# A graph layer with a mixture of experts on one core: normalising x ahead of the edges, moving the zeros back in the queue, and gathering four packs ahead into DRAM

## The edit

x is loaded ahead of the edge arrays and normalised first (VectorE the even windows, GpSimd the odd ones, ScalarE none); the edge work of VectorE comes after the pruning of W, beside the h matmuls. The zeros of the slot inputs are written after the overflow records and the put-by packs. The overflow gather comes after two packs. The first 24 packs use 12 places in turn instead of the first 12 only; packs 20 to 23 are gathered ahead of all others, stored in DRAM, and loaded back by SyncE when their places are free. The groups are 12, 11, 10, 9, 7 windows instead of 12, 12, 10, 9, 6; a group's scatter comes 8, 5, 5, 5, 4 slots after its last pack instead of 4, and its expert tiles 2 slots after the scatter, as before. In a slot of VectorE the sum and the scale of a window, and on ScalarE the square root, move behind the expert work.

```diff
 EXTRA = 5
+EARLY = 24
+SPILL = (20, 21, 22, 23)
 NS = 12
 NREC, NLOCKB, NX, NXG, NXO, NXR, NW1 = 8, 4, 4, 16, 3, 4, 3
-GROUPS = (12, 12, 10, 9, 6)
-SCATTER_LAG = 4
-FFN_LAG = 6
+GROUPS = (12, 11, 10, 9, 7)
+SCATTER_LAGS = (8, 5, 5, 5, 4)
+FFN_LAG = 2
 FFN_RATES = (2, 2, 2, 3, 3)
...
     for g in range(len(GROUPS)):
-        slot = max(slot, last_pack[g] + FFN_LAG)
+        slot = max(slot, last_pack[g] + SCATTER_LAGS[g] + FFN_LAG)
         begin_at.append(slot)
...
         combine_in.setdefault(combine_at[w], []).append(w)
-    scatter_in = {last_pack[g] + SCATTER_LAG: g for g in range(len(GROUPS))}
+    scatter_in = {last_pack[g] + SCATTER_LAGS[g]: g for g in range(len(GROUPS))}
+    spill_dram = nc.dram_tensor("put_by", (len(SPILL) * P, PSIZE), F32).ap()
     h_dram = nc.dram_tensor("h_rows", (WINDOWS * P, HROW), F32).ap()
...
         places += [big[:, q * PSIZE:(q + 1) * PSIZE].rearrange("p (u d) -> p u d", u=UN) for q in range(EXTRA)]
-        place_of, turn_of, before_in = [], [], []
...
+        place_of, landed, before_in = [], [], []
+        count_of = [0] * RINGED
+        for n in range(len(SPILL)):
+            count_of[RINGED - len(SPILL) + n] += 16 * UN
         for i in range(PACKS):
-            q = i if i < PERM + EXTRA else (i - PERM - EXTRA) % PERM
+            q = i % RINGED if i < EARLY else (i - EARLY) % PERM
             earlier = [j for j in range(i) if place_of[j] == q]
             place_of.append(q)
-            turn_of.append(len(earlier) + 1)
+            count_of[q] += 0 if i in SPILL else 16 * UN
+            landed.append(count_of[q])
             before_in.append(earlier[-1] if earlier else None)
...
+                for q in range(QUADS):
+                    for w in quad_windows(q):
+                        if w % 2 == 1:
+                            pool.wait_ge(scale1, q + 1)
+                            if q >= 2:
+                                pool.wait_ge(turned1, q - 1)
+                            g.tensor_scalar(xn[:, q % 2, w % QUAD, :], xin[:, w, :], mv[:, w, 0:1], rstd[:, w:w + 1],
+                                            ALU.subtract, ALU.mult).then_inc(xn_pool, 1)
                 pool.wait_ge(edges_in, 9 * 16)
...
-                for q in range(QUADS):
-                    for w in quad_windows(q):
-                        if w % QUAD == 3:
-                            pool.wait_ge(scale1, q + 1)
-                            if q >= 2:
-                                pool.wait_ge(turned1, q - 1)
-                            g.tensor_scalar(xn[:, q % 2, 3, :], xin[:, w, :], mv[:, w, 0:1], rstd[:, w:w + 1],
-                                            ALU.subtract, ALU.mult).then_inc(xn_pool, 1)
+                def gather_rows(q, records, half):
+                    idx = records.bitcast(I32)
+                    for u in range(UN):
+                        g.indirect_dma_start(places[q][:, u, :], None, h_dram,
+                                             bass.IndirectOffsetOnAxis(ap=idx[:, half * UN + u, 0:1], axis=0)
+                                             ).then_inc(gathered[q], 16)
+                def gather_ahead(n):
+                    if n % 2 == 0:
+                        pool.wait_ge(spill_rec, 16 * (len(SPILL) // 2))
+                    gather_rows(RINGED - len(SPILL) + n, recs_spill[:, n // 2, :, :], n % 2)
...
                         pool.wait_ge(messages_up, UN * (before_in[i] + 1))
-                    idx = recs[:, w % NREC, :, :].bitcast(I32)
-                    for u in range(UN):
-                        c = (i % 2) * UN + u
-                        g.indirect_dma_start(places[q][:, u, :], None, h_dram,
-                                             bass.IndirectOffsetOnAxis(ap=idx[:, c, 0:1], axis=0)
-                                             ).then_inc(gathered[q], 16)
-                def gather_over(r):
+                    elif q >= RINGED - len(SPILL):
+                        pool.wait_ge(spilled, 16 * len(SPILL))
+                    gather_rows(q, recs[:, w % NREC, :, :], i % 2)
+                def gather_over(r, first):
                     pool.wait_ge(over_rec, (r + 1) * 16)
-                    pool.wait_ge(over_gate, r + 1)
-                    g.tensor_tensor(pool_gate[:, :], zeros[:, 0:1], zeros[:, 1:2], ALU.add).then_inc(over_gate, 1)
+                    if not first:
+                        pool.wait_ge(over_gate, r)
+                        g.tensor_tensor(pool_gate[:, :], zeros[:, 0:1], zeros[:, 1:2], ALU.add).then_inc(over_gate, 1)
                     g.indirect_dma_start(G_o[:, :], None, h_dram,
...
                 pool.sem_inc(over_gate, 1)
-                gather_over(0)
+                pool.wait_ge(over_ready, 1)
+                pool.wait_ge(lock_up, 1)
+                for n in range(len(SPILL)):
+                    gather_ahead(n)
                 for i in range(SLOTS):
-                    if i < PACKS:
+                    if i < PACKS and i not in SPILL:
                         gather_pack(i)
-                    if i == PERM + EXTRA - 1:
+                    if i == 1:
+                        gather_over(0, True)
+                    if i == RINGED - 1:
                         pool.wait_ge(over_ready, 1)
...
                         with pool.Fori(0, rounds) as r:
-                            gather_over(r + 1)
+                            gather_over(r + 1, False)
                     if i in scatter_in:
...
                 sp.wait_ge(cleared, 1)
+                for q in range(0, QUADS, 2):
+                    load_quad(sp, q)
+                sp.wait_ge(cleared, 3)
                 for a, dram in enumerate((dst, src, edge_weight)):
...
                                  ).then_inc(edges_in, 16)
-                sp.wait_ge(cleared, 3)
                 sp.dma_start(lock_i[0:LPART, :], node_lock.rearrange("(p e) -> p e", e=LROW)).then_inc(lock_in, 16)
-                for q in range(0, QUADS, 2):
-                    load_quad(sp, q)
                 chunks = EXPERTS * HC
...
+                sp.wait_ge(consts, 1)
+                sp.dma_start(xb_dram[0:N, :], x).then_inc(x_copied, 16)
+                sp.dma_start(xb_dram[N:WINDOWS * P, :], zeros[0:WINDOWS * P - N, :]).then_inc(x_copied, 16)
                 sp.wait_ge(rec_parts, 1)
...
                 sp.dma_start(rec_dram[0:EPAD, :].rearrange("(p e) c -> p e c", p=P), rec[:, :, :]).then_inc(rec_out, 16)
-                sp.wait_ge(consts, 1)
                 sp.dma_start(rec_dram[EPAD:EPAD + SPAN, :].rearrange("(p e) c -> p e c", p=P), sentinel[:, :, :]
                              ).then_inc(rec_out, 16)
-                sp.dma_start(xb_dram[0:N, :], x).then_inc(x_copied, 16)
-                sp.dma_start(xb_dram[N:WINDOWS * P, :], zeros[0:WINDOWS * P - N, :]).then_inc(x_copied, 16)
-                sp.wait_ge(lock_kept, 1)
-                sp.dma_start(lock_dram, lockhist[0:WINDOWS, :]).then_inc(lock_out, 16)
                 bases = [None]
...
+                def store_h(t):
+                    sp.wait_ge(h_norm, t + 1)
+                    sp.dma_start(h_dram[t * HGROUP * P:(t + 1) * HGROUP * P, :].rearrange("(w p) d -> p w d", p=P),
+                                 hrow[:, t % 2]).then_inc(h_out[t % 2], 16)
+                for t in range(HGROUPS - 3):
+                    store_h(t)
                 sp.wait_ge(base_ready, 1)
                 sp.wait_ge(rec_out, 32)
-                sp.wait_ge(lock_out, 16)
+                for n in range(len(SPILL) // 2):
+                    at = value(sp, base_i[0:1, SPILL[2 * n] // 2:SPILL[2 * n] // 2 + 1], E)
+                    sp.dma_start(recs_spill[:, n, :, :],
+                                 rec_dram[bass.ds(at[0] if isinstance(at, (list, tuple)) else at, SPAN), :]
+                                 .rearrange("(p e) c -> p e c", p=P)).then_inc(spill_rec, 16)
                 for w in range(NREC - 1):
                     load_records(w)
+                for t in range(HGROUPS - 3, HGROUPS):
+                    store_h(t)
+                sp.wait_ge(lock_kept, 1)
+                sp.dma_start(lock_dram, lockhist[0:WINDOWS, :]).then_inc(lock_out, 16)
+                sp.wait_ge(lock_out, 16)
                 for w in range(3):
                     load_lock(w)
-                for s in range(HGROUPS):
-                    sp.wait_ge(h_norm, s + 1)
-                    sp.dma_start(h_dram[s * HGROUP * P:(s + 1) * HGROUP * P, :].rearrange("(w p) d -> p w d", p=P),
-                                 hrow[:, s % 2]).then_inc(h_out[s % 2], 16)
-                for g in range(len(GROUPS)):
-                    sp.dma_start(xs_dram[g].rearrange("(a p) d -> p a d", p=P),
-                                 zeros[:, :].unsqueeze(1).to_broadcast([P, tiles_of[g], D])).then_inc(zeroed, 16)
...
                 load_over(0, True)
+                for n in range(len(SPILL)):
+                    q = RINGED - len(SPILL) + n
+                    sp.wait_ge(gathered[q], 16 * UN)
```

(61 more changed lines are left out.)

## The computation

```python
def _L0_gnn_ref(x, edge_index, edge_weight, node_lock, W, b):   # 6250 nodes, 106250 edges sorted by dst, D = 256
    norm_node_in = jnp.linalg.norm(x, axis=0)
    norm_all_in = jnp.linalg.norm(norm_node_in) / f_in
    thr_wi = THR_W * norm_all_in / norm_node_in
    W_pruned = jnp.where(jnp.abs(W) < thr_wi[None, :], 0.0, W)
    W_eff = jnp.where(norm_all_in > 1e-08, W_pruned, W)
    h = x @ W_eff.T
    src, dst = (edge_index[0], edge_index[1])
    locked = jnp.zeros((n,), dtype=bool).at[node_lock].set(True)
    lock = locked[dst] | (src == dst)
    msg = edge_weight[:, None] * h[src]
    norm_feat_msg = jnp.linalg.norm(msg, axis=1)
    norm_all_msg = jnp.sum(norm_feat_msg) / msg.shape[0]
    mask0 = (norm_feat_msg < THR_A * norm_all_msg) & ~lock
    msg = jnp.where(mask0[:, None], 0.0, msg)
    return jax.ops.segment_sum(msg, dst, num_segments=n) + b
...
x = x + _L0_gnn_ref(_layernorm(x), ...)
x = x + _L0_ffn_ref(_layernorm(x), ...)   # 8 experts, the best 2 of each row, 256 -> 512 (gelu) -> 256
```

## The kernel as it stood

| | before |
|---|---|
| median of the times | 1843.29 us (1841.91 to 1847.72) |
| the profiled execution, its time and its span | 1842.6 us, 1840.9 us |
| busy, PE / VectorE / ScalarE / GpSimd | 74% / 50% / 39% / 59% of the span |
| mean granted TensorE clock | 0.817 of full speed |
| mean DMA rate | 176 GB/s |

### Profiler output for the unedited kernel

How to read it: one execution, slowest core, us unless ns; L and a number is a source line. 1 busy time by engine, 2 the same in 40 slices (tenths; PEclk the granted TensorE clock), 3 DMA queues, 4 the chain that set the end, 5 groups by cost and what they waited for, 6 DMA issues and landing times.

```text
span 1840.9 us, 24581 instructions
## 1 busy us (share of the span) xinstructions
PE 1361.0 (74%) x6776; PEld 1110.5 (60%) x6776; DVE 919.4 (50%) x2840; ACT 721.8 (39%) x1912; POOL 1081.3 (59%) x1112
## 2 busy tenths in 40 slices
PE   1499999957766369999625899962889953898592
PEld 0385555546555258888514788852778842887481
DVE  6535767665555245555414555542555543454232
ACT  2870000054553146666214556622554622452120
POOL 2200577547574677777677777747777757731412
PEclk9995555577877679999756999976899976999796
DMA  9149533234453258886336778725788725774673
GB/s 314 63 127 319 153 91 90 69 100 128 149 168 85 95 180 244 252 256 201 108 120 185 248 243 257 235 86 156 206 259 255 228 91 164 230 225 148 190 245 95
DMA packets 206737, 324.84 MB, mean 176 GB/s; under 512 B 37084, under 2 KB 137251, under 8 KB 206219
## 3 DMA queue, kind: packets, MB, share of 16 engines
q1 hardware_dynamic: 146443, 173.67, 28.9%
q0 software_dynamic: 52608, 142.00, 27.8%
q10 hardware_dynamic: 7552, 7.60, 1.3%
HBM read 254.29 MB, written 75.25 MB: 179 GB/s over the span
## 4 chain that ended last, share of the span: by engine, by line
PE 44%; POOL 16%; ACT 11%; DVE 11%; issue 10%; DMA 6%; SPq 1%; DVEq 0%; ACTq 0%; POOLq 0%
PE ps L690 12%; PE ps L713 10%; POOL ring L409 10%; PE ps L775 8%; PE ps L762 8%; ACT keep L871 6%; POOL slot_inputs L426 5%; DMA ring<-h_rows,recs 3%; PE ps L674 2%; DVE S L1150 1%; DMA big<-in_L_ffn_W_dram 1%; POOL work L440 1%; PE ps L742 1%; DMA work<-x_rows 1%; ACT L896 1%
## 5 line engine op out<-in xcount | busy, mean ns | idle before, releaser
L409 POOL DMA_INDIRECT ring<-h_rows,recs x837 | 812.0, 970 | 272.4 <-issue 246.5
L713 PE MATMUL ps<-ring,S 128*128 128x256 f32 x1674 | 445.5, 425 | 141.9 <-DVE S L1150 141.9
L871 ACT ACTIVATE keep<-lockb,coef 128x128 f32<-128x128 f32 x882 | 350.1, 481 | 435.3 <-DVE coef L1143 435.3
L713 PEld LDWEIGHTS ps<-ring,S 128*128 128x128 f32 x1674 | 354.3, 216 | 211.1 <-DVE S L1150 153.4
L1150 DVE SCALAR_TENSOR_TENSOR S<-iota_row,coef,keep 128x128 f32<-128x128 f32 x882 | 290.4, 351 | 83.8 <-ACT keep L871 55.1
L762 PE MATMUL ps<-work,big 128*128 128x128 f32 x2128 | 276.5, 286 | 5.5 <-DMA big<-in_L_ffn_W_dram 5.4
L762 PEld LDWEIGHTS ps<-work,big 128*128 128x128 f32 x2128 | 265.3, 203 | 7.4 <-DMA big<-in_L_ffn_W_dram 6.7
L775 PE MATMUL ps<-big,work 128*128 x1064 | 258.8, 387 | 9.4 <-ACT work L896 7.7
L690 PE MATMUL ps<-work 128*128 128x147 bf16 x832 | 226.9, 453 | 0.0
L775 PEld LDWEIGHTS ps<-big,work 128*128 128x128 f32 x1064 | 195.9, 194 | 35.5 <-issue 13.6
L896 ACT ACTIVATE work<-ps,param_cols 128x128 f32<-128x128 f32 x532 | 150.4, 368 | 134.4 <-PE ps L762 133.1
(11 more groups left out here) (209 smaller groups left out, 1102.5 us busy)
## 6 DMA issues: line engine op xcount, KB each, us to landing
big<-in_L_ffn_W_dram SPq DMA_DIRECT2D x133, 512.0 KB, 5.4
big<-slot_inputs SPq DMA_DIRECT2D x133, 128.0 KB, 4.0
slot_outputs<-work SPq DMA_DIRECT2D x133, 128.0 KB
ring<-h_rows,recs POOLq DMA_INDIRECT x837, 3.3
slot_inputs<-zeros SPq DMA_DIRECT2D x2, 3968.0 KB, 21.6
h_rows<-ring SPq DMA_DIRECT2D x7, 899.5 KB, 5.0
xw<-x_rows SPq DMA_DIRECT2D x49, 128.0 KB
x_rows<-xw SPq DMA_DIRECT2D x49, 128.0 KB, 3.6
```

The lines of the kernel that those rows point to most:

```text
L409: g.indirect_dma_start(places[q][:, u, :], None, h_dram, bass.IndirectOffsetOnAxis(ap=idx[:, c, 0:1], axis=0)).then_inc(gathered[q], 16)
L713: pe.matmul(ps[:, w % 2, 0:D], S[:, t % NS, :], places[place_of[i]][:, u, 0:D], start=(c == 0), stop=(c == COLS - 1)).then_inc(messages_up, 1)
L871: act.activation(keep[:, i % 2, u, :], lockb[:, w % NLOCKB, :], ACT.Identity, scale=coef[:, i % 2, 5, u:u + 1], bias=coef[:, i % 2, 4, u:u ...
```

## Measured

Change in run time: -5.4%.

The kernel after takes 1745.2 us (median, 1743.65 to 1747.11) against 1842.6 us (1841.72 to 1847.72) in the same comparison: a ratio of 0.9462, 95% interval 0.9441 to 0.9483, or 97 us less. The profiled execution of after has a span of 1744.3 us.

What follows compares the result with a forecast made beforehand. The prediction took GpSimd's gathers, one every 1.25 us, to pace the kernel from the threshold to the last pack. From 1843 us it took 82 for the earlier last gather and added 11 for the tail: 1772 us, range 1742 to 1812.

Steps and rivals of the forecast that it cites:

- The first gather: Start of GpSimd's gathers, after the h matmuls and the start of the histogram: near 113 us, 85 us earlier.
- An earlier start alone: GpSimd before the threshold: sixteen packs gathered by about 293 us, then some 58 us waiting for places, where it waited 32.
- Waiting stays near 110 us in all: GpSimd's waits between first and last gather: total near 110 us, so the last gather comes about 82 us earlier.
- the wait from the sixteenth pack to the first free place: GpSimd after gathering sixteen packs by about 293 us: some 58 us of waiting for places, where it waited 32.
- the later waits for places: GpSimd's waits for places further on: 17 and 20 us, let in by having more places.
- the four shorter waits at scatters: GpSimd at scatters, the four shorter of five waits, 62 us together: most of this taken away.
- The scatter lags: GpSimd at scatters: lags of 8 and 5 instead of 4 take away most of four waits, 62 us together.
- The tail: End of the kernel: the last group has 7 windows instead of 6, two tiles and one combine more, about 11 us.
- The strongest case for slower: Late stages: TensorE's FFN and message matmuls hold, lead lost in waits, longer tail and lags outweigh front: 1855 us; slower 0.04.

## Looking back

### Why the prediction was right in direction and range, and where its sum was off

The forecast was 1772 us, in a range of 1742 to 1812; measured were 1745.2. The main cause of the 97 us is that GpSimd, which issues every gather and paces the kernel, starts its last gather 121 us earlier (1504.3 us instead of 1625.2). In terms of its time that is 84 us of earlier start and 44 us less waiting, less 8 us more of issue; the stretch behind the last gather gives back 24 us. Three parts of the change bring this about, and each was measured by taking it out of the kernel after. The earlier front (normalising x, pruning W, the h matmuls) is worth 30 us: with a delay of 30 us put back in it the kernel took 1775.5 us. Four packs put by (gathered ahead of all others and stored in DRAM) together with the longer scatter lags (the number of slots, one pack each, between the last pack of a group of windows and the scatter of its rows) are worth 65 us: without both it took 1809.9 us. The new order of VectorE's and ScalarE's work inside a slot is worth 11 us: with the old one it took 1756.3 us. The parts interact, so they need not add up to 97. The later zeros, the later overflow gather and the new group sizes were not taken out of the kernel after. The later zeros alone, in the kernel before, brought the first gather 50 us forward and were worth nothing; that the put-by packs need that time is argued from their 52 us of gathering before the threshold, not shown by a run.

- **The first gather, right, with some luck.** It was put near 113 us, 85 us earlier; it came at 114.4, 84 us earlier. The h matmuls began 5 us later than said (62.8 us, 58 was said) and the histogram 7 us later (109.4, 102 was said), and the first gather followed 5 us behind that instead of 11, so two misses nearly cancel. The histogram's length was unchanged at 226.9 us with a granted clock of 0.50, the lower of the two levels, as said.
- **An earlier start alone, right to distrust.** The prediction did not count the 115 us wait behind the zeros as gain, but asked what GpSimd would do with the time. In the kernel before, with nothing changed but the zeros moved back, the first gather came 49.5 us earlier, GpSimd waited 72.9 us for the threshold instead of 25.0, and the time stayed (1843.0 against 1843.6 us).
- **"Waiting stays near 110 us in all": the step that failed.** It fell from 107.0 to 62.6 us. Two of its terms were too large and one was too small. First, the wait from the sixteenth pack to the first free place was put at 58 us and was 28.7 (24.6 for the threshold, 4.1 for the place), because a gather costs more while the histogram runs: 145 gathers lie between 114.4 and 325.7 us, 1.46 us each, not 1.25, so sixteen packs end at 326 us and not at 293. The trace of the kernel before had this price: its first 108 gathers start between 198.6 and 353.8 us, 1.45 us apart. As 36 more gathers than before now lie in that stage, part of the shorter wait is paid in issue (7.7 us). Second, the later waits for places were put at 17 and 20 us and were nothing and 3.8 us. The estimate took 8.3 us a pack, 16.5 us a window, from the old chain and overlooked the new order inside a slot, by which a window of the first group takes 14.9 us. With the old order put back, the second of these waits was there with 19.4 us; the first was only 2.4 us even then, so the order does not explain it, and what made it so short stays open. Third, some 15 us were left for the four shorter waits at scatters, which had been 62 us together; they were 28.4 us (7.8, 17.3, nothing and 3.3 us).
- **The scatter lags, misread in what they are worth.** They were counted as most of 62 us of old waiting saved; 34 us of it were saved. But with every lag at 4 again the kernel took 1806.8 us, 61.6 more than after, and GpSimd stood 56 us at the first scatter. The lag of 8 does not merely shorten an old wait of 22 us: it keeps the lead that the four put-by packs build. The test is the pair of kernels with lags of 4: with the packs put by 1806.8 us, without them 1809.9 us. With the new lags the same packs are worth 34.8 us (1780.0 against 1745.2).
- **The tail, undersized.** Counted from the last gather it is 24.3 us longer, 240.0 instead of 215.7; 11 us were forecast. The windows view shows where, from the last gather to the routing of the last group and from there to the end, before and then after (stretch and its length; busy us of TensorE, its weight loads, VectorE, ScalarE and GpSimd with counts; granted clock, DMA share, GB/s):

```profile
1625.00:1691.00 66.00, 58.65 (x379) 53.09 (x378) 32.45 (x109) 28.27 (x76) 6.74 (x7) 0.99 0.60 192
1691.00:1841.00 150.00, 88.97 (x566) 80.26 (x566) 41.49 (x116) 26.67 (x87) 42.73 (x42) 0.81 0.53 166
```

```profile
1504.00:1577.00 73.00, 60.85 (x369) 54.88 (x367) 31.30 (x103) 29.13 (x77) 4.73 (x6) 0.94 0.45 144
1577.00:1744.00 167.00, 86.10 (x562) 78.43 (x562) 41.92 (x119) 25.33 (x86) 46.54 (x46) 0.76 0.51 159
```

  Before the routing 7 us are added, behind it 17. TensorE is 89% and 83% busy in the first stretch and waits only 8 us in either, which points to TensorE as what holds the end once the gathers are through, with expert tiles of the fourth group still to do; that the rest was 226 us with lags of 4 and 231 us with the old order in a slot, where the last gather came later, agrees. The stretch behind the routing is 166 to 169 us in all six profiled kernels with 7 windows in the last group, whatever else was changed, and 150 us in the two with 6. Of the 17 us, 7 lie between the routing and the first expert tile of the last group (14 scatters instead of 12, and a longer wait for the tile's rows), 7 in its 21 tiles instead of 19, and 3 behind them. So the larger last group goes with the 17 us; the kernel after with the old groups was not run, and the cause is to that extent argued.

Together: the last gather came 39 us earlier than forecast and the tail was 13 us longer than forecast, which makes 26 of the 27 us between forecast and measurement. That the total came so near is in part luck, as misses of either sign stand against each other in it. The strongest case for slower was that TensorE's matmuls, not the gathers, hold the late stages. It did not hold ahead of the last gather: the 30 us put back in the front came through whole. Behind the last gather TensorE may hold the end, as above.

### What to carry to other kernels

Where one engine paces a kernel, write its time as first issue + issue + waits + rest, and ask of each saved microsecond at which of its next waits it will be given back: 49 us of earlier start bought nothing while there was no buffer free to gather into, and four packs gathered ahead bought nothing while the next fixed point of the schedule, a scatter, stood still. Buffer, order and lag are one lever; change them together, and test them together as well as one by one, since taking out the put-by packs alone cost 35 us, the longer lags alone 62 us, and both together 65 us, not 97. Take a price from the stage in which it will be paid: a gather was 1.46 us beside the histogram and 1.25 us elsewhere. And read the pace of the other engines in the new order of work, not in the old chain.

### What the runs showed of the hardware

A gather costs GpSimd more while VectorE makes the one-hot matrices of the histogram. One gather in three is 1.50 us instead of 0.95. The timeline of both engines in the kernel after:

```profile
257.56 0.95 POOL L424 DMA_INDIRECT ring<-h_rows,recs  x1 [0.30 <-issue]
257.81 0.57 DVE L1144 TENSOR_TENSOR work<-work 128x784 bf16<-128x784 bf16 x1 [1.36 <-PE ps L740]
258.29 1.22 DVE L1146 TENSOR_TENSOR work<-work 128x2048 bf16<-128x2048 bf16 x1
258.81 1.52 POOL L424 DMA_INDIRECT ring<-h_rows,recs  x1 [0.30 <-issue]
259.43 1.37 DVE L1148 TENSOR_TENSOR work<-work 128x2352 bf16<-128x2352 bf16 x1
260.63 0.99 POOL L424 DMA_INDIRECT big<-h_rows,recs  x1 [0.30 <-issue]
```

The gather at 258.81 us starts inside the comparison at 258.29, whose successor starts at 259.43, 0.62 us later, and it is 0.57 us longer than its neighbour; a gather that was already running when the comparison began is not. The pattern repeats every 4.36 us with VectorE's batches, and it has no exception in the stage: the 48 gathers that start inside this comparison took 1.46 to 1.53 us, and the 48 that start between them while VectorE stands idle took 0.94 to 0.95. Nearly all of the rest start 0.17 us before the end of the multiplication and took 0.98 to 1.00. In each case a gather grew by about what was left of VectorE's instruction, less 0.12 us.

Behind the threshold it goes with where VectorE reads. In the kernel after, 31 gathers start inside an addition that has one input in PSUM, with up to 0.42 us of it left, and took 0.94 to 0.96 us. Of those that start inside the addition of the bias, which has both inputs in SBUF, one took 1.19:

```profile
422.80 0.42 DVE L1223 TENSOR_TENSOR xw<-xw,bias_b 128x256 f32<-128x256 f32 x1
...
422.85 1.19 POOL L424 DMA_INDIRECT ring<-h_rows,recs  x1 [0.30 <-issue]
```

Gathers that start in the first 0.1 us of a short VectorE instruction are mostly not delayed, and why is not known. The rest fits a gather that waits for VectorE's running instruction to end, but no run took the comparisons away, so the cause is not shown. The Trainium skill, SBUF — State Buffer, section "Who interferes with whom", says that a VectorE instruction with two SBUF inputs contends with a GpSimd instruction that reads SBUF, and that the order of issue decides which of them blocks; the comparisons here have two SBUF inputs and a gather reads its indices from SBUF, so the trace agrees, in the gathers that grew and in the 31 that did not. Over the sixteen packs it is about 30 us (an estimate: 145 gathers, 0.21 us each), which in this kernel only shortened a wait.
